# Graph layers on one core: GpSimd waits for landed rows after every four tiles of gathered rows

## The edit

`gather` waits halfway through the tiles of a chunk until the first half has landed (`ROWS // 2`), with the token addition behind the wait. In l0 there is also a wait between the gathers into `D` and those into `S`, for the rows of `D` of the same chunk; the wait on `D` ahead of the chunk is gone, as it is then fulfilled. A chunk of l0 so has four waits where it had one, and a chunk of l1a, l2 and l3 two where it had one.

```diff
             def gather(rows, dest, source, bound, index, c):
-                for s in tiles_of(c):
+                for n, s in enumerate(tiles_of(c)):
+                    if 2 * n == len(tiles_of(c)):
+                        pool.wait_ge(*done(rows, c, ROWS // 2))
+                        carry_waits()
                     pool.indirect_dma_start(
                         chunk_rows(dest, c, s), None, source,
                         bass.IndirectOffsetOnAxis(ap=index[:, c * TPC + s:c * TPC + s + 1], axis=0),
                         ...
             for c in range(CH):
-                pool.wait_ge(*done("l0_rowsD", c - 1))
                 pool.wait_ge(*done("l0_rows", c - 1))
                 carry_waits()
                 gather("l0_rowsD", D, x, last_node, dstc, c)
+                pool.wait_ge(*done("l0_rowsD", c))
+                carry_waits()
                 gather("l0_rows", S, x, last_node, srcc, c)
```

## What the kernel has to compute

```python
src, dst                      # 25,000 edges, dst sorted
def layer0(x):                # an MLP on each edge gives its weight e
    h = leaky_relu(concat(x_source[src], x_target[dst], edge_attr_8 @ W_edge.T) @ W1.T + b1)
    e = relu(leaky_relu(h @ W2.T + b2) @ W3.T + b3)
    return segment_sum(e * x_source[src], dst) + x_target
x = layernorm(x + layer0(x))
x = layernorm(x + layer1(x))  # softmax over the edges of a target, weighted sum of z[src]
x = layernorm(x + layer2(x))  # mean over the edges of a target of (x[src], attr) @ W
x = layernorm(x + layer3(x))  # segment_sum(norm * (x[src] @ weight[edge_type])), relu
```

## Baseline

| | before |
|---|---|
| median of 3 runs | 2280.56 us (2277.3 to 2286.02) |
| profiled execution: time / span | 2278.13 / 2276.3 us |
| TensorE matmul busy | 1708.8 us (75%) |
| VectorE busy | 1476.0 us (65%) |
| GpSimd busy | 1294.2 us (57%) |
| ScalarE busy | 778.5 us (34%) |
| 980 indirect gathers, busy | 595.9 + 209.0 + 198.5 us |
| 196 indirect stores of the output, busy | 203.2 us |
| granted TensorE clock, mean | 0.887 of full speed |

### Its profile

The page is one execution under the profiler, slowest core; times in us unless marked ns, Lnnn a source line. Parts: engine busy times, 40 slices in busy tenths (PEclk is TensorE's granted clock), DMA queues, the critical chain, the costliest instruction groups (busy, mean ns, idle before and its releaser), DMA issues. The chain is left out here.

```text
span 2276.3 us, 28514 instructions
## 1 busy us (share of the span) xinstructions
PE 1708.8 (75%) x8954; PEld 1207.1 (53%) x8954; DVE 1476.0 (65%) x3179; ACT 778.5 (34%) x1608; POOL 1294.2 (57%) x1359
## 2 busy tenths in 40 slices
PE   5778888778858888865777667777578887777774
PEld 3556556555647777755666534444366554333332
DVE  4576676666755556567887645555468777676775
ACT  1233233323335445433444422222255544111111
POOL 7676766767336666601211266666366666777555
PEclk9898899889978889877888878998899999998998
DMA  4232223223212222212333312222133232333331
GB/s 113 56 83 71 72 75 81 70 72 80 63 39 61 60 61 70 61 44 95 109 113 108 98 56 79 78 78 81 52 85 100 85 91 86 86 104 98 97 95 43
DMA packets 131466, 179.26 MB, mean 79 GB/s; under 512 B 37525, under 2 KB 54692, under 8 KB 131190
## 3 DMA queue, kind: packets, MB, share of 16 engines
q1 hardware_dynamic: 82886, 135.50, 19.5%
q0 software_dynamic: 37632, 22.27, 5.1%
q10 hardware_dynamic: 10800, 19.67, 2.3%
HBM read 140.74 MB, written 52.91 MB: 85 GB/s over the span
## 5 line engine op out<-in xcount | busy, mean ns | idle before, releaser
L454 POOL DMA_INDIRECT S<-dtab,qcol x588 | 595.9, 1013 | 168.5 <-issue 157.7
L806 PE MATMUL bank<-EB,relw 128*128 128x512 f32 x400 | 215.0, 689 | 49.5 <-DVE EB L1433 49.5
L454 POOL DMA_INDIRECT S<-in_x,srcc x196 | 209.0, 1066 | 59.7 <-issue 59.7
L1170 DVE TENSOR_REDUCE asmall<-NT 128x8 f32<-128x512 f32 x300 | 196.8, 680 | 67.1 <-ACT NT L849 67.1
L454 POOL DMA_INDIRECT D<-in_x,dstc x196 | 198.5, 1013 | 65.2 <-issue 65.1
L514 POOL DMA_INDIRECT out<-S,outc x196 | 203.2, 1037 | 56.0 <-issue 52.6
L441 POOL TENSOR_TENSOR token<-token 1x1 f32<-1x1 f32 x125 | 36.3, 290 | 339.9 <-DMA S<-dtab,qcol 150.6
L587 PEld LDWEIGHTS bank<-folded,NT 128*128 128x128 f32 x1600 | 221.3, 200 | 8.9
L587 PE MATMUL bank<-folded,NT 128*128 128x128 f32 x1600 | 220.8, 283 | 0.0
L594 PE MATMUL bank<-w,S 128*128 128x128 f32 x300 | 65.7, 358 | 181.2 <-DMA S<-dtab,qcol 142.3
L1244 DVE TENSOR_TENSOR_SCAN EB<-stream,carry,EB 64x512 f32<-64x512 f32 x150 | 192.2, 1281 | 11.9 <-POOL EB L498 8.3
(11 more groups left out here) (216 smaller groups left out, 3486.6 us busy)
## 6 DMA issues: line engine op xcount, KB each, us to landing
NT<-in_xT SPq DMA_DIRECT2D x100, 256.0 KB, 3.3
out<-NT SPq DMA_DIRECT2D x100, 256.0 KB, 2.1
stream<-keep_flat SPq DMA_DIRECT2D x150, 128.0 KB, 3.0
dtab<-EB ACTq DMA_DIRECT2D x50, 256.0 KB, 3.2
stream<-low_flat SPq DMA_DIRECT2D x50, 256.0 KB, 3.5
w<-high_flat SPq DMA_DIRECT2D x50, 256.0 KB, 3.9
S<-dtab,qcol POOLq DMA_INDIRECT x588, 2.4
near<-src_flat SPq DMA_DIRECT2D x50, 150.0 KB
```

What stands on the lines that cost most here:

```text
L454: pool.indirect_dma_start(chunk_rows(dest, c, s), None, source, bass.IndirectOffsetOnAxis(ap=index[:, c * TPC + s:c * TPC + s + 1], axis=0 ...
L806: mm = pe.matmul(bank[5 + h][:, :], relw[:, i, g, :, :].rearrange("p k m -> p (k m)"), low_x[i][h], start=i == 0, stop=i == 1)
L1170: dve.tensor_reduce(asmall[:, layer, 0, :], rows64(node_sq[layer]), AX.X, ALU.add).then_inc(signal(f"a_ss{layer}", i), 1)
```

## Forecast, written ahead of the run

The prediction took GpSimd's gathers to set the pace of l0, l1a and l2, with l3 bound by computation and stores. 2281 + 176 (l0) + 52 (l1a) + 57 (l2) + 8 (l3) = 2574 us, range 2535 to 2610.

## On the chip

Change in run time: +9.2%.

| | before | after |
|---|---|---|
| median | 2281.65 us (8 runs, 2274.53 to 2286.02) | 2491.38 us (8 runs, 2483.63 to 2496.32) |
| ratio to before | | 1.092, 95% interval 1.0895 to 1.094 |
| profiled execution: span | 2276.3 us | 2490.4 us |
| granted TensorE clock, mean | 0.887 | 0.857 |

The kernel is 9.2% slower, some 210 us. Costliest groups of the page of the kernel before, then of the one after: line engine op, count | busy, mean ns of one | idle before, and what ended most of it.

A forecast was written before the change was run, and what follows sets the result against it.

The forecast's parts named there:

- The gathers of l0, l1a and l2 set the pace: In three of the four gathering stages GpSimd's gathers, 1.30 us each, set the pace and no consumer holds them up.
- In l3 the waits are hidden: In l3 computation is slower than the gathers, so these are free; stores begin 57 us later but end near 2275: +8 us.
- A wait costs 2.5 us in l0 and 2.3 us elsewhere: Price of each added wait beyond the normal step: 75 in l0 give 188 us, 25 in l1a 57 us, l2 +57.
- Nothing is removed but a wait that was always fulfilled, counted as nothing: In l0 the only thing removed is an always fulfilled wait; the sum holds no gain for it.
- The consumers of l0 lag by 12 us, which hides as much: In l0 TensorE takes up the last chunk some 12 us behind its landing; this hides 12 of 188 us: +176 us.
- In l1a 5 us hidden: In l1a node blocks hide a little of the 57 us of added waits, so +52 us.
- the 57 us: In l1a, 25 added waits of 2.3 us each, before the little that node blocks hide.
- In l2 all is paid: In l2 TensorE waits for landed rows once in every chunk, so all the added waits count: +57 us.
- The 12 waits of 52.1 us: TensorE's waits for landed rows in l2 before the change, read as one per chunk within 210 us.
- The direction: The whole kernel gets slower by over 0.5%, chance 0.97.

## Afterwards

### Why the prediction was right in direction and wrong in size

The prediction was 2574 us, 293 us more than before; measured were 2491.38 us, 210 us more. The stages are l0, l1a, l1b, l2 and l3, in this order; in all but l1b GpSimd gathers rows for 25 chunks. A step is the time from the start of the last gather ahead of a wait to the start of the next gather; two gathers without a wait between them stand 1.30 us apart.

**Main cause of the outcome.** The kernel went from 2281.65 to 2491.38 us because GpSimd now stands still for landing rows 150 times more often, in stages whose pace its gathers set. With all added waits and token additions in place, but each waiting for rows that had landed long before, the kernel took 2294.70 us, 16 us over the 2278.73 us of the kernel before beside it. So over nine tenths of the loss is the time from an issued gather to its landed rows. The Trainium skill, "DMA: Bandwidth & Descriptors", section "Anatomy of one DMA — SWDGE (gpsimd) path", puts a fixed cost of about 2.0 us on a DMA of GpSimd's, most of it the receipt behind the last byte. This trace is near it: a gather lands 2.2 us (least) and 2.5 us (median) after its issue, before and after the change.

**The gathers of l0, l1a and l2 set the pace: right.** With the l0 part of the change alone the kernel took 2402.62 us, 123.9 us more than the kernel before beside it. By the stages of the two traces l0 grew by 132.1 us, l2 by 54.3, l1a by 23.5 and l1b, without gathers, by 1.1.

**In l3 the waits are hidden: right.** Its gathers got 47.9 us longer (312.3 to 360.2 us), but the stage with its stores grew by 3.1 us, with 8 predicted. The stores began later and then waited less for their rows: GpSimd's waits for normalised rows fell from 47.0 to 8.5 us.

**A wait costs 2.5 us in l0 and 2.3 us elsewhere: the step that failed.** These were the costs of the waits that stood at the chunks' ends already, and they were put on all the added ones. The steps across the added waits were shorter: 3.31 us in the mean in l0, 2.89 in l1a and 2.93 in l2, which is 2.0, 1.6 and 1.6 us over the normal 1.30. And the old ones became shorter in two stages: from 3.94 to 3.50 us in l0 and from 3.53 to 2.81 in l1a, while in l2 they went from 3.38 to 3.47. In all, l0 gathers for 134.0 us more, or 1.79 us for each of its 75 waits, l1a for 24.5 us or 0.98 for each of 25, and l2 for 55.5 us or 2.22. That l2 came near its 57 us is in part luck: 12 of the 55.5 us are gathers that themselves took longer (198.1 to 210.1 us), which the prediction did not have.

A wait in a quiet moment is a step of 2.8 to 2.9 us, 1.5 to 1.6 us over the normal one. In l1a it becomes 3.5 to 4.4 us when the sync engine issues a node block's store within half a us of the last gather, with a load behind it. The number of such transfers did not grow with the waits: of the steps in l0 19 of 24 were over 3.3 us, and after the change 37 of 99; in l1a 15 of 24, and after 1 of 49. (The other engines take all nodes through the layers in blocks, beside the chunks; each block is a 256 KB load and a 256 KB store.) These had been issued right at the chunk's last gather. After the change they were issued some 2.5 us ahead of it, so that even the 24 waits that stood there before were freed.

This was tested. With the node transfers of the kernel before cut to 8 of 512 columns, the mean wait of l1a fell from 2.18 to 1.45 us and its gathers from 308.8 to 290.8 us. With the same cut in both kernels the added waits of l1a cost 43.5 us, where they cost 24.5 without it: 19 us of the change's price in l1a had been given back by the collisions that it dissolved. In l0, cutting the attribute and keep transfers as well brought the mean step from 3.94 to 3.49 us. With the one wait between the target and the source rows of a chunk of l0 added alone, the kernel took 2310.42 us, 31 us more for 25 waits, where 2.5 us each would have been 62. The Trainium skill, same page, section "Issuing engines are not separate DMA queues", says that DMAs issued by the scalar, sync and gpsimd engines run on the same 16 DMA engines and interleave. By that, a gather of GpSimd's lands late behind the sync engine's store, as the trace shows.

**Nothing is removed but a wait that was always fulfilled, counted as nothing: not quite.** At the chunk ends of l0 the next gather started 0.68 us behind the token addition in the mean, and after the change 0.33. That is 0.35 us of the 0.44 by which these 24 steps became shorter, some 8 us. Kernels without the fulfilled wait also wait for landed rows within a chunk, so whether the dropped wait or the shorter run of gathers gives this back is not shown.

**The consumers of l0 lag by 12 us, which hides as much: wrong as well, the other way.** The lag was read from the last chunk, which has 4 tiles instead of 8 and so is gathered in half the time. At the chunk before it, the last gather started at 581.64 us and TensorE took up those rows at 586.60, 2.4 us behind the token addition that its landing released (584.19). Of the 134.0 us that the gathers of l0 got longer, the stage took over 132.1. With 2 us hidden and the price of 2.5 us the sum for l0 would have been 186 us; so the price was off by 54 us there, and the lag, too large by 10 us, made up for 10 of them.

**In l1a 5 us hidden: it was 1 us** (24.5 us of gathering became 23.5 of the stage). The term that missed there was the 57 us.

**In l2 all is paid: right.** 55.5 us of gathering became 54.3 of the stage. TensorE's waits for landed rows in l2 grew from 94.8 to 131.7 us, 24 times before and after. The 12 waits of 52.1 us that the prediction put down to 210 us lie in the first 156 us of l2, which begins at 1304.

**The range of 2535 to 2610 us** was laid around the same price, 2.3 to 2.8 us per wait. The measured 2491 us answers to 1.8 us per added wait in l0, 1.0 in l1a and 2.2 in l2, if all that changed is put on the added waits. The direction, given 97 in 100, was right.

### What to carry to other kernels

Price an added wait for a DMA by the quiet ones of its kind (here 1.5 to 1.6 us; for the 125 waits of l0, l1a and l2 an estimate of 188 to 200 us, where the three stages grew by 209.9), and look beside each long one for a transfer of another engine at the same moment; the mean of the existing waits holds those collisions, and they are not multiplied with the waits. Where an engine issues gathers one behind another and is what the others wait for, each full drain costs the quiet step across it less a normal step (here 2.8 - 1.3 = 1.5 us) and more beside other traffic, while a wait for something issued a chunk earlier cost 0.1. Read a consumer's lag on a full chunk, not on the short last one.

### What the runs showed of the hardware that was not expected

- A wait that is already fulfilled, with a 1x1 addition behind it, costs next to nothing between two gathers on GpSimd: 1.34 us from gather to gather in place of 1.30, and 1.36 to 1.48 in the means of l0. The addition starts right behind the gather, and it took the place of most of the 0.30 us of idle time between gathers.
- The last gather's landing is late by about 1 us when a 256 KB store is issued within half a us of it, with a 256 KB load behind it (a step of 3.85 against 2.75 us), and not when they are issued 0.8 us or more ahead (steps of 2.71 to 3.08 in l1a before).
- Eight gathers in a row land as fast as four: the step behind 8 gathers was 2.80 us (l1a, small node transfers, before), behind 4 it was 2.88 (the same cut, after the change). Behind 16 the rows land as soon as well: at the chunk ends of l0 the token addition followed the last gather's start by 2.55 us at the least behind 16 (before), and by 2.53 behind 8 (one l0 wait alone).
- At the chunk ends of l0 the next gather started 0.65 us or more behind the token addition in every kernel that waits there for both the target and the source rows, and 0.33 to 0.34 us in every kernel that waits for the source rows alone.
